# Moving aggregation and W1 products between the steps of the last LSTM period

### What is the reference?

```
h  = relu(layernorm(x))                             # x [8, 1024, 128]
h  = relu(adj @ (h @ Wg0 + bg0));  h = relu(adj @ (h @ Wg1 + bg1))
for p in 1..4:                                      # LSTM over windows of p rows
    last = lstm_last(Wih[p-1], Whh[p-1], bias, windows of h)
    h[:, last row of each window] = last
x  = x + h
f  = relu(layernorm(x))
A  = adj + I;  A_hat = A * dinv[:, None] * dinv[None, :]
agg = A_hat @ f                                     # per batch
hid = relu(batchnorm(agg @ W1.T + b1))              # statistics over all batches
out = x + batchnorm(hid @ W2.T + b2)
```

### What was edited?

On TensorE, in the period without a front batch, the second chunk's high part of `back` is done in two lots behind steps 2 and 4 (before: in one behind step 6), its low part behind step 6 (before: 7), and the W1 products in pairs behind steps 6 and 8 (before: 8 and 9). The aggregation of `late` has its first chunk behind steps 9 (high, whole) and 10 (low), and its second behind steps 11, 12 (high, in two lots) and 13 (low). Before, the first chunk was behind steps 9, 10 and 11, and the second behind 12 and 13 with its low part in the stage after the period. ScalarE copies the first pair of W1 products behind step 7 in place of 8. Nothing is added or left out, and no other period changes.

```diff
@@ ScalarE
-                    if back is not None and k in ((8, 9) if front is None else (9, 10)):
-                        first = 2 * (k - (8 if front is None else 9))
+                    if back is not None and k in ((7, 9) if front is None else (9, 10)):
+                        first = k - 7 if front is None else 2 * (k - 9)
                         hidden(back, first, front)
                         hidden(back, first + 1, front)
@@ TensorE
-                    if k == (2 if front is not None else 6) and back is not None:
-                        normalised_hi(back, 1, ended)
-                    if k == (3 if front is not None else 7) and back is not None:
+                    if k == 2 and back is not None:
+                        normalised_hi(back, 1, ended, ALL_TILES if front is not None else FIRST_TILES)
+                    if k == 4 and back is not None and front is None:
+                        normalised_hi(back, 1, ended, LAST_TILES)
+                    if k == (3 if front is not None else 6) and back is not None:
                         normalised_lo(back, 1)
@@
-                    if k in (8, 9) and front is None and back is not None:
-                        for n in range(2 * (k - 8), 2 * (k - 8) + 2):
+                    if k in (6, 8) and front is None and back is not None:
+                        for n in range(k - 6, k - 4):
                             hidden(back, n, front)
@@
                     if late is not None and lstm is not None:
                         if k == 9:
-                            normalised_hi(late, 0, tiles=FIRST_TILES)
+                            normalised_hi(late, 0)
                         if k == 10:
-                            normalised_hi(late, 0, tiles=LAST_TILES)
+                            normalised_lo(late, 0)
                         if k == 11:
-                            normalised_lo(late, 0)
+                            normalised_hi(late, 1, tiles=FIRST_TILES)
                         if k == 12:
-                            normalised_hi(late, 1, tiles=FIRST_TILES)
+                            normalised_hi(late, 1, tiles=LAST_TILES)
                         if k == 13:
-                            normalised_hi(late, 1, tiles=LAST_TILES)
+                            normalised_lo(late, 1)
                 if late is not None and lstm is None:
-                    normalised_lo(late, 1)
                     hidden(late, 0, front)
```

### What did one profiled run look like?

One profiled execution on the slowest core, in us unless ns is written; L12 is line 12 of the kernel. 1 busy time (PEld: TensorE's weight loads), 2 busy tenths in 40 slices (PEclk: granted clock), 3 DMA queues, 4 the chain that ended last, 5 costly groups with the idle time before them and its releaser, 6 DMA issues.

```text
span 673.0 us, 11442 instructions
## 1 busy us (share of the span) xinstructions
PE 639.3 (95%) x3748; PEld 557.8 (83%) x3748; DVE 502.7 (75%) x1351; ACT 333.7 (50%) x751; POOL 44.5 (7%) x61
## 2 busy tenths in 40 slices
PE   7989988979999999999999999999999989989985
PEld 6778777868998899889988899889988979878444
DVE  6977777777678777868787787777785677778675
ACT  5676445543453536353554444444535364422924
POOL 2501010011001000101010100110010001010000
PEclk9989999998999999999999999999999999999998
DMA  8950000000000100010000000010000000002606
GB/s 304 296 202 1 1 1 32 1 33 0 1 32 33 64 0 32 19 54 24 0 0 26 36 0 0 0 63 1 1 0 1 1 1 1 0 1 100 245 0 250
DMA packets 15339, 31.30 MB, mean 47 GB/s; under 512 B 2496, under 2 KB 3392, under 8 KB 15296
## 3 DMA queue, kind: packets, MB, share of 16 engines
q1 hardware_dynamic: 14864, 30.57, 12.3%
q10 hardware_dynamic: 432, 0.20, 0.1%
HBM read 20.80 MB, written 9.96 MB: 46 GB/s over the span
## 4 chain that ended last, share of the span: by engine, by line
PE 76%; DVE 13%; issue 7%; ACT 3%; POOL 1%; POOLq 0%; DVEq 0%; ACTq 0%
PE bank L1240 29%; PE bank L1163 12%; PE bank L1165 11%; PE bank L1164 11%; PE bank L1250 3%; PE bank L1249 3%; PE bank L1226 2%; DVE rec L851 1%; ACT cell_tanh L579 1%; PE bank L1237 1%; DVE state_lo L733 1%; PE bank L1537 1%; DVE norm L758 1%; DVE state_hi L731 1%; PE bank L1195 1%
## 5 line engine op out<-in xcount | busy, mean ns | idle before, releaser
L574 ACT ACTIVATE gate<-bank,bias 128x258 f32<-128x258 f32 (+1 forms) x392 | 170.6, 504 | 148.0 <-PE bank L1165 146.2
L1163 PE MATMUL bank<-state_hi,wih_hi 128*128 128x258 f32 (+1 forms) x392 | 121.3, 310 | 11.6 <-DVE state_lo L733 11.0
L1164 PE MATMUL bank<-state_lo,wih_hi 128*128 128x258 f32 (+1 forms) x392 | 118.7, 303 | 0.0
L1165 PE MATMUL bank<-state_hi,wih_lo 128*128 128x258 f32 (+1 forms) x392 | 118.6, 303 | 0.0
L1240 PE MATMUL bank<-adj_hi,y_hi 128*128 128x512 f32 x240 | 96.2, 401 | 2.3 <-DVE dinv_row L825 1.7
L1240 PE MATMUL bank<-adj_lo,y_hi 128*128 128x512 f32 x240 | 94.8, 395 | 0.0
L579 ACT ACTIVATE cell_tanh<-cell 128x258 f32<-128x258 f32 (+1 forms) x112 | 50.5, 451 | 84.4 <-DVE cell L840 56.7
L1163 PEld LDWEIGHTS bank<-state_hi,wih_hi 128*128 128x128 f32 x392 | 74.6, 190 | 19.9 <-DVE state_lo L733 12.3
L851 DVE TENSOR_TENSOR rec<-gate,cell_tanh 128x258 f32<-128x258 f32 (+1 forms) x104 | 48.8, 469 | 55.5 <-ACT cell_tanh L579 55.5
L1164 PEld LDWEIGHTS bank<-state_lo,wih_hi 128*128 128x128 f32 x392 | 75.0, 191 | 3.0 <-issue 0.2
L1165 PEld LDWEIGHTS bank<-state_hi,wih_lo 128*128 128x128 f32 x392 | 75.0, 191 | 0.0
(11 more groups left out here) (201 smaller groups left out, 1171.0 us busy)
## 6 DMA issues: line engine op xcount, KB each, us to landing
hidden_scratch<-hb SPq DMA_DIRECT2D x16, 256.0 KB, 2.0
hidden<-hidden_scratch SPq DMA_DIRECT2D x4, 1024.0 KB, 9.1
xa<-x_dram SPq DMA_DIRECT2D x7, 512.0 KB, 4.2
xa<-adj_t_dram SPq DMA_DIRECT2D x4, 512.0 KB, 8.6
rows_over_f<-adj_rows_dram SPq DMA_DIRECT2D x4, 512.0 KB, 5.9
out_dram<-xa SPq DMA_DIRECT2D x4, 512.0 KB, 3.3
adj_over_own<-adj_t_dram SPq DMA_DIRECT2D x3, 512.0 KB, 11.1
x_scratch<-xa SPq DMA_DIRECT2D x3, 512.0 KB, 2.6
```

Of the source, the lines that this page charges most:

```text
L574: act.activation(gate[:, q, st.own], gate_ps[q][:, 0:n], ACT.Tanh if q == CELL else ACT.Sigmoid, bias=bias[:, (st.p - 1) * GATES + q:(st.p ...
L1163: pe.matmul(bank, a_hi, b_hi, start=first, stop=False)
L1164: pe.matmul(bank, a_hi, b_lo, start=False, stop=False)
L1165: return pe.matmul(bank, a_lo, b_hi, start=False, stop=last)
```

### How fast was the old version?

| what | value |
|---|---|
| the profiled execution: own time, span | 674.77 us, 673.0 us |
| TensorE busy | 639.3 us, 95% of the span |
| VectorE busy | 502.7 us, 75% |
| ScalarE busy | 333.7 us, 50% |
| chain that ended last, share of TensorE | 76% |
| chain that ended last, share of VectorE | 13% |
| granted TensorE clock, mean | 0.991 |

### Faster or slower?

The kernel needs nearly the same time, 0.22% more.

The changed kernel takes 675.79 us (median of 14, 675.09 to 677.53), the kernel before 674.2 us in the same comparison (median of 14, 672.33 to 675.73). The ratio is 1.0022, 95% interval 1.0013 to 1.0031. The profiled execution of the changed kernel took 675.41 us, with a span of 673.6 us.

What follows compares the result with a forecast made beforehand. In the last LSTM period, the later of recurrence and TensorE's stream was to set each step. Sum: 673.5 - 0.3 (period) + 1.1 (clock fall) = 674.3 us; predicted 674.2 us, range 672.4 to 675.7.

Steps and rivals of the forecast that it cites:

- no change that counts: Whole kernel: time within 0.3% of before, chance 0.84; faster by over 0.3% had 0.06, slower by over 0.3% had 0.10.
- 0.3 us gained in the last LSTM period: Last LSTM period: filled waits and an earlier step 10 move the end of step 13 by about 0.3 us only.
- a fall of TensorE's clock: Behind the wait after step 13: some 3 us at 1.2 GHz, 1.5 us lost, less 0.4 us of slack.
- the length of the wait: Behind step 13, ahead of the last batch's f_hi: the 1.59 us wait grows to about 3.7 us.
- 0.4 us of slack at the second f_hi: Last batch's aggregation behind the wait: slack at the next f_hi takes 0.4 us off the 1.5 us clock loss.
- the start of LSTM step 10: Last LSTM period: 3.75 us of aggregation behind step 9 just outlasts the recurrence, so step 10 starts some 0.2 us earlier.
- The waits of 0.78 and 1.07 us ahead of steps 3 and 4: Last LSTM period: an aggregation half of 1.9 us behind step 2 fills these waits.
- the recurrent part of step 8: Last LSTM period: it no longer queues behind the low-order aggregation, which gives about 0.45 us back.

Runs made afterwards that it cites:

- a second comparison: The unaltered changed kernel timed again against the kernel before, beside three follow-up runs on one chip: 674.85 us, ratio 1.0011 (0.9998 to 1.0025).

### Why was the prediction right or wrong?

The forecast was 674.2 us from 673.5, no change that counts with a small loss inside it: 0.3 us gained in the last LSTM period, about 1.1 us lost to a fall of TensorE's clock behind it. Timed, the change costs 0.22% (0.13 to 0.31%), about 1.5 us of 674.2; a second comparison had 0.11% (-0.02 to 0.25%). The direction and the cause were right, but the gain did not come, and the loss in the traces was smaller. The 673.5 us was a median of 3 executions; over 14 the kernel before takes 674.2 us, so it is the difference that can be compared, 0.7 us forecast and 1.5 us timed.

**The main cause: the clock.** Behind the LSTM's last step (step 13), TensorE transposes the state and then waits for f_hi, the high part of the last batch's features. The change takes 1.9 us of aggregation out of the place between the two, and f_hi comes no earlier, because it hangs on step 13, the residual and the layer norm. TensorE's wait grew from 1.59 to 3.45 us, the granted clock fell from 1.00 to 0.50 for about 3.4 us, and the stretch from the transposes to the first W1 product of the last batch grew from 19.29 to 20.05 us (20.10 in a second profile). With 13 idle products in that wait and nothing else altered the clock stayed at 1.00, the stretch was 19.28 us, and the kernel took 673.95 us beside 674.61 for the kernel before. That shows the cause of the longer stretch; the forecast had it, and nearly the length of the wait (3.7 us said, 3.45 found).

The Trainium skill, "TensorE: Matmul & The Clock Gate", section "HAM oscillation — how this bites in real kernels", describes the same pattern in another kernel: waits between bursts of products let the clock drop, and each next burst starts at the low rate. The trace agrees in both profiles of the changed kernel, with 0.50 behind the 3.45 us wait. By the penalty in the Trainium skill, "TensorE: Matmul & The Clock Gate", section "Terms" (time at the low level times one half), the estimate is 1.5 us for the 3.1 us in which TensorE worked at 0.50. The traces have 1.4 us: the first lot of aggregation behind the wait ran from 602.72 us until the next lot began at 607.96, 5.24 us. In the run with 26 idle products, where the clock was 1.00 and the next lot also followed without a wait, it ran from 605.00 to 608.85, 3.85 us.

**The loss of 1.1 us was somewhat too high.** The forecast had 1.5 us lost at half speed, less 0.4 us of slack at the second f_hi. Measured, the slack was larger, 0.6 us. In the kernel before the first lot began at 602.61 us and its last product at 606.24. The next lot could have followed at about 606.47 (products start 0.23 us apart), which makes 3.86 us for the lot, 1.38 less than in the changed kernel. But it waited for the second f_hi:

```profile
606.24 0.40 PE L1240 MATMUL bank<-adj_lo,f_hi 128*128 128x512 f32 x1
606.98 0.50 PE L1240 MATMUL bank<-adj_hi,f_hi 128*128 128x512 f32 x1 [0.34 <-DVE f_hi L914]
```

That is 0.51 us of slack, and 0.11 us more because the first product behind that wait takes 0.34 us to the next one instead of 0.23. In the changed kernel both are gone, so 1.38 - 0.62 = 0.76 us is left, the measured growth of the stretch.

**The gain of 0.3 us in the period was wrong.** The period took 56.54 us against 56.56. The step that failed is the start of LSTM step 10, forecast 0.2 us earlier because the whole first chunk of batch 6's aggregation would just outlast the recurrence. The waits of 0.78 and 1.07 us ahead of steps 3 and 4 did shrink to 0 and 0.23 us, and the recurrent part of step 8 did come 0.43 us earlier (0.45 forecast). All these are counted from the transposes that begin the period, which came 0.14 us later in the changed kernel's profile. But f_hi of batch 6 came only 0.33 us earlier, and the whole first chunk behind it took from 574.57 to 578.45 us, 3.88 us, not 3.75. So step 10 waited for TensorE's queue instead of its state, and started 0.07 us late. With the early half of the change alone, where only half a chunk stands there, step 10 waits 1.32 us for its state and the period takes 56.24 us: 0.32 us are gained, and the whole chunk behind step 9 gives them back.

**Luck.** In the profiles the two stretches together changed by 0.74 us, beside 0.8 us in the forecast's sum. That agreement is luck: a gain of 0.3 us that did not come and a loss that was 0.3 us smaller than forecast cancel.

**The rivals.** The early half alone, batch 5's aggregation and W1 products in steps 2 to 8, cost 0.03% (-0.1 to 0.15%), so this part of the new order is not what costs. The late half alone, batch 6's aggregation from step 9 on, cost 0.25% (0.12 to 0.39%). Its profile shows 0.92 us of that behind step 13 and 0.71 us in the period, so alone it also costs inside the period. In the full change, whose period is as long as before, it takes back the early half's gain of 0.32 us. What costs is the last move, of 1.9 us of aggregation from behind the transposes to behind step 13. With that move alone undone the kernel took 673.98 us beside 674.61 for the kernel before. In that run's profile the clock fell as well, but the fall met work with a wait behind it, which shrank from 1.59 to 0.63 us, and the stretch was 19.75 us, 0.30 less than in the changed kernel. Without the clock the longer wait costs nothing: the run with 13 idle products has the same order of work and took 19.28 us.

**What stays open.** The two profiles of the changed kernel give 0.76 and 0.81 us for the stretch, the timing of 14 executions each gives 1.5 us (0.9 to 2.1). The rest was not traced. Apart from the fall behind step 13, the profiles of the kernel before and of the changed kernel have their falls at the same places before the last microseconds (near 42, 152 and 657 us), so they do not show it. It may lie in falls elsewhere in other executions, and the granted clocks of the timed executions fit that. In the second comparison the mean was 0.9892 over 12 executions of the changed kernel and 0.9919 over 35 of the kernel before; one fall of 3.4 us to 0.50 lowers the mean over 673 us by 0.0025. In the first comparison the changed kernel had 0.9879, half a fall lower still.

### What carries over to other kernels?

Before work is moved out of a place ahead of a wait, read what that wait hangs on. If it hangs on another engine's chain, the work moved away only turns into idle time, and here a wait of 3.45 us was followed by a clock at half speed, which cost 0.76 us of span. Where TensorE must wait, keep cheap work there or fill it with idle products sized from a trace to end before the releaser; and if the clock is to fall anyway, let it fall ahead of work that has a wait behind it.

### What did the runs show of the hardware that was not expected?

- A fall of the clock is not a fixed property of a wait. Waits of 0.78 and 1.07 us in a row left the clock at 1.00 in the kernel before, and waits of 0.78 and 1.06 us in the run with the late half alone were followed by 0.50 from about 549.3 us. The wait of 2.3 us at 41.7 us was followed by 0.50 in the kernel before, while the run with 13 idle products, with the same wait of 2.32 us (at 42.3 us), had 1.00 over all of 40 to 48 us.
- Ahead of the last LSTM period all kernels have the same work, and the place of a fall goes with what it costs. The first transposes of that period started at 540.10 to 540.46 us in the four profiles with falls near 42 and 152 us, and at 540.34 us in the late half alone, which had only the one near 153 us. In the three profiles with a fall near 86 or 109 us they started at 541.26 to 542.04 us. That nothing else differs there was not shown.
- In the output stage the clock fell near 657 us in the kernel before, in both profiles of the changed kernel and in the late half alone, and not in the other four. From the first output transposes to the end of the span it took 18.17 to 18.48 us with the fall, and 17.03 to 17.07 us without it in three of the four (15.78 us in the run with 26 products). These 1.1 to 1.4 us are more than the change itself moved in the trace, so one profile or a few timings can't judge a change of this size. Windows of the kernel before and of the run with 13 idle products:

```profile
657.00:661.00 4.00, 4.00 (x22) 3.73 (x20) 2.32 (x2) 2.94 (x3) 0.00 (x0) 0.58 0.46 173
```

```profile
657.00:661.00 4.00, 3.07 (x24) 2.57 (x24) 2.96 (x4) 3.95 (x4) 0.00 (x0) 1.00 0.38 141
```

- Each of the idle products, of plain 32-bit floats with 128 columns, left two records in the trace. The 26 of them took 5.96 us, 0.229 us each, as much as a product of 512 columns of rounded parts (start to start 0.23 us).
